# Another order of the field pairs: three fields loaded twice, six rows done in two parts

## What was changed

Three fields are loaded twice instead of five, and eight are early instead of seven, which leaves thirteen between. The six lowest of those have two rows each: first one with the eight early fields, then one with the other fields between. Loads of the first rows are issued 21 pairs ahead of their row instead of 10, the others 7 pairs ahead. A joined piece takes the free pair of pages that has been free longest, instead of the first in the list of free pages.

```diff
-TWICE = 5
-EARLY = 7
+TWICE = 3
+EARLY = 8
+
+LATE = 6
...
-X_AHEAD = 10
+
+X_AHEAD_EARLY = 21
+X_AHEAD = 7
...
-        rows += [(i, list(early) + list(range(i + 1, fields - EARLY)), 1) for i in reversed(between)]
+        rows += [(i, list(early) + list(between)[i + 1 - TWICE:], 1) for i in reversed(between[LATE:])]
+        rows += [(i, list(early), 1) for i in reversed(between[:LATE])]
+        rows += [(i, list(between)[i + 1 - TWICE:], 1) for i in reversed(between[:LATE])]
         rows += [(i, list(between), 2) for i in reversed(twice)]
...
-        for r, (i, _, nth) in enumerate(rows[1:], 1):
-            loads[max(0, self.first[r] - X_AHEAD)].append((i, nth))
+        known = {(fields - 2, 1)}
+        for r, (i, _, nth) in enumerate(rows):
+            ahead = X_AHEAD_EARLY if r < EARLY - 1 + TWICE else X_AHEAD
+            if (i, nth) not in known:
+                loads[max(0, self.first[r] - ahead)].append((i, nth))
+                known.add((i, nth))
...
                 low = [k for k in free if k % 2 == 0 and k + 1 in free]
+                low.sort(key=lambda k: max(free_since[k], free_since[k + 1]))
```

## The computation

```python
pairs = np.array(list(itertools.combinations(range(F), 2)), dtype=np.int32)
pi, pj = (pairs[:, 0], pairs[:, 1])
xi = x[:, pi, :]
xj = x[:, pj, :]
p = jnp.einsum('bpe,pef->bpf', xi, W) * xj
```

## Baseline

| | before |
|---|---|
| median of three runs | 823.13 us (822.73 to 824.14) |
| profiled execution, its own time | 823.88 us |
| its span in the trace | 822.0 us |
| TensorE busy | 769.5 us (94%) |
| VectorE busy | 680.1 us (83%) |
| GpSimd busy | 245.6 us (30%) |
| ScalarE busy | 150.4 us (18%) |
| results stored | 289.41 MB |
| single stores of 1024 KB, issue to landing | 13.9 us (51 of them) |
| joined stores of 2048 KB, issue to landing | 18.5 us (112 of them) |

### One profiled run, no edit

One profiled execution on the slowest core, in us unless ns is written; L12 is line 12 of the kernel. 1 busy time (PEld: TensorE's weight loads), 2 busy tenths in 40 slices (PEclk: granted clock), 3 DMA queues, 4 the chain that ended last, 5 costly groups with the idle time before them and its releaser, 6 DMA issues.

```text
span 822.0 us, 9195 instructions
## 1 busy us (share of the span) xinstructions
PE 769.5 (94%) x3312; PEld 623.6 (76%) x3312; DVE 680.1 (83%) x582; ACT 150.4 (18%) x389; POOL 245.6 (30%) x364
## 2 busy tenths in 40 slices
PE   4999999999999979997999999998989999999991
PEld 3788888888877767776787778776768888888881
DVE  2999999989988877895888788896969989989992
ACT  3332222112222112120212121110201221221200
POOL 6553333223333132231313131231311331322310
PEclk9999999999999999999999999999999999999996
DMA  8899999999999999999999999999979999999997
GB/s 348 316 427 424 426 426 429 428 427 427 426 427 427 430 430 425 425 430 427 408 412 429 415 421 421 420 401 389 407 283 399 425 430 427 426 428 427 426 431 322
DMA packets 38637, 338.51 MB, mean 412 GB/s; under 512 B 4288, under 2 KB 4288, under 8 KB 14144
## 3 DMA queue, kind: packets, MB, share of 16 engines
q1 hardware_dynamic: 25776, 296.50, 85.6%
q10 hardware_dynamic: 12816, 41.42, 12.8%
HBM read 48.50 MB, written 289.41 MB: 411 GB/s over the span
## 4 chain that ended last, share of the span: by engine, by line
PE 49%; DMA 36%; DVE 9%; issue 2%; POOL 1%; SPq 0%; ACT 0%; DVEq 0%; ACTq 0%
DMA out_dram<-pages 35%; PE prod_ps L273 16%; PE prod_ps L274 16%; PE prod_ps L275 16%; DVE pages L370 8%; DMA pages<-x_dram 1%; DVE x_lo L345 1%; POOL x_lo L237 1%; DVE pages L375 0%; SPq L194 0%; ACT x_hi L314 0%; SPq L184 0%; DVEq L147 0%; POOL w_lo L229 0%; SPq L188 0%
## 5 line engine op out<-in xcount | busy, mean ns | idle before, releaser
L370 DVE TENSOR_TENSOR pages<-prod_ps,pages 128x1024 f32<-128x1024 f32 x550 | 645.7, 1217 | 99.6 <-DMA out_dram<-pages 72.1
L273 PE MATMUL prod_ps<-x_hi,w_hi 128*128 128x512 f32 x1104 | 436.3, 395 | 36.0 <-DVE pages L370 19.0
L274 PE MATMUL prod_ps<-x_lo,w_hi 128*128 128x512 f32 x1104 | 433.7, 393 | 0.0
L275 PE MATMUL prod_ps<-x_hi,w_lo 128*128 128x512 f32 x1104 | 433.6, 393 | 0.0
L229 POOL TENSOR_TENSOR w_lo<-w_sb,w_hi 128x128 fp32r<-128x128 f32 x276 | 131.3, 476 | 521.2 <-ACT w_hi L301 515.2
L273 PEld LDWEIGHTS prod_ps<-x_hi,w_hi 128*128 128x128 f32 x1104 | 209.2, 190 | 95.1 <-issue 33.5
L275 PEld LDWEIGHTS prod_ps<-x_hi,w_lo 128*128 128x128 f32 x1104 | 209.4, 190 | 44.5
L274 PEld LDWEIGHTS prod_ps<-x_lo,w_hi 128*128 128x128 f32 x1104 | 209.1, 189 | 41.9
L301 ACT CAST w_hi<-w_sb 128x128 fp32r<-128x128 f32 x276 | 82.1, 299 | 621.1 <-PE prod_ps L275 611.6
L237 POOL TENSOR_TENSOR x_lo<-pages,x_hi 128x512 fp32r<-128x512 f32 x84 | 115.3, 1375 | 25.8 <-ACT x_hi L314 23.1
L314 ACT CAST x_hi<-pages 128x512 fp32r<-128x512 f32 x112 | 69.1, 622 | 20.0 <-PE prod_ps L275 9.3
## 6 DMA issues: line engine op xcount, KB each, us to landing
out_dram<-pages SPq DMA_DIRECT2D x112, 2048.0 KB, 18.5
out_dram<-pages SPq DMA_DIRECT2D x51, 1024.0 KB, 13.9
pages<-x_dram ACTq DMA_DIRECT2D x23, 1024.0 KB, 12.8
w_sb<-w_dram ACTq DMA_DIRECT2D x66, 256.0 KB, 10.2
pages<-x_dram SPq DMA_DIRECT2D x5, 1024.0 KB, 11.7
pages<-x_dram SPq DMA_DIRECT2D x4, 256.0 KB, 4.1
out_dram<-pages SPq DMA_DIRECT2D x4, 256.0 KB, 14.2
w_sb<-w_dram SPq DMA_DIRECT2D x3, 256.0 KB, 7.5
```

Of the source, the lines that this page charges most:

```text
L273: nc.tensor.matmul(prods[:, cols(b)], hi[:], x_hi[g % X_SLOTS][:], start=True, stop=False)
L274: nc.tensor.matmul(prods[:, cols(b)], hi[:], x_lo[g % X_SLOTS][:], start=False, stop=False)
L275: nc.tensor.matmul(prods[:, cols(b)], lo[:], x_hi[g % X_SLOTS][:], start=False, stop=True).then_inc(prod_ready, 1)
L370: nc.vector.tensor_tensor(page[k][:, half], prod_ps[q % 2][:, half], src[:, half], ALU.mult).then_inc(piece_done, 1)
```

## Timing with the edit

Run time went down by 0.51%.

The changed kernel takes 819.32 us (median of five runs, 818.95 to 819.66) against 823.46 us before: a ratio of 0.9949, 95% interval 0.9934 to 0.9963. It is faster by 4.1 us, where 10 us had been forecast. The profiled execution's span went from 822.0 to 817.2 us.

A forecast was written before the change was run, and what follows sets the result against it. Transfers were taken to bound most of the kernel, with TensorE's limit close behind 640 us. 823 - 5 - 3 - 4 + 3 + 2 = 816, less 3 for fewer waits: 813 us, range 804 to 822.

The forecast's parts named there:

- the charge of 3 us for the shortage of pages: First parts: about eight pairs with only three pages left for results, where five were the fewest before; 3 us more.
- the 3 us promised for fewer waits elsewhere: Across the kernel: pages chosen by rest throughout mean fewer waits, worth another 3 us.
- Two fewer loads, 4.9 us: Transfers: two loads of 1.05 MB are removed, 4.9 us less at 428 GB/s.
- The hole at the start, 3 us: At 20 to 30 us: more and earlier early loads fill the hole where DMA moved 278 GB/s, worth 3 us.
- The sort gives back 4 us of the gap near 606 us: At 600 to 620 us: sorting by rest takes a pair that left long ago, 4 of 7 us back.
- TensorE bound behind that, 2 us: Second parts, 57 pairs without loads: bound by TensorE at 2.71 us a pair, not 2.60; 2 us less gained.
- More rows cost next to nothing: Four extra rows: next to no cost, since four row changes lie in the full TensorE stretch.
- The way to a slower kernel that the prediction named: Three to five pages, 24 pairs: store round trips exposed, 1 us a pair, ending at 832 us; chance of slower 0.10.

## Afterwards

### Why the prediction missed

The forecast was 813 us, 10 us gained; 819.32 us was measured, 4.1 us gained. The main cause of the measured outcome: the loads of the first rows, issued up to 21 pairs ahead, fill a hole in the transfers near 25 us and bring nearly the whole gain, and the new order of rows gives back what it saves, most of it in a shortage of pages. With the old order put back and the early loads kept, the kernel takes 819.87 us, a ratio to before of 0.9948, the same as the change's 0.9949; with the new order and the loads late as before, it takes 822.76 us, 0.9986. The step of the forecast that failed most is the charge of 3 us for the shortage of pages; the 3 us promised for fewer waits elsewhere failed whole. Point by point:

- **Two fewer loads, 4.9 us.** Right as bytes: 336.41 MB instead of 338.51. As time they were paid for again: the transfers lost 31.1 us in gaps before and 31.2 us after, against 428 GB/s.
- **The hole at the start, 3 us.** Right: at 20 to 30 us the rate went from 278 to 431 GB/s, and the first 60 us lose 4.2 us less.
- **The sort gives back 4 us of the gap near 606 us.** The step that gave the sort as the reason failed. The sort alone on the kernel before took 824.03 us (ratio 0.9998, 0.9988 to 1.0007), with a wait of 5.78 us still there. The gap did vanish (600 to 620 us ran at 271 GB/s before, and behind 540 us VectorE now waits for no store), but through the new order: where joined stores begin again, an untouched pair of pages left by early fields stands first, with the sort or without it. I had read a list of pages as if its sort key knew which stores had landed.
- **Three pages for results instead of five, 3 us.** This is the term that sank the sum. The mechanism was right and the size was not: 380 to 540 us, where six rows are done with the early fields alone, loses 9.8 us more than before. I had charged for about eight pairs with three pages, from the 392 GB/s of the kernel before at five to six. But the shortage lasts for three rows of eight pairs: with six pages the transfers run at 422 GB/s, with five, four and three at 380, 370 and 371, and these three rows lose 3.1, 3.7 and 3.6 us against 428. The kernel before had lost about 3.5 us at 560 to 600 us, mostly with five pages (391 GB/s); set against that, the net charge is an estimated 6 us. When four fields gave up their pages before these rows, with the same bytes but most stores joined, the last three took 23.6 to 25.3 us instead of 27 and the kernel 812.51 us.
- **TensorE bound behind that, 2 us.** Right in kind, too small. The second parts, 57 pairs without loads, run from 543 to 698 us: at 550 to 698 us TensorE is busy 148.00 of 148.00 us and the transfers run at 412 GB/s, 5.5 us lost against 428; behind 698 us they run at 428. TensorE works without a pause from about 530 us on, so it cannot catch up what the shortage held back. Without the third matmul in the last 96 pairs the kernel took 814.68 us.
- **Fewer waits elsewhere, 3 us.** Wrong: 60 to 380 us loses 0.7 us before and after. No row had shown a wait there that the choice of pages would take away.
- **More rows cost next to nothing.** Right: TensorE is busy 140.00 of 140.00 us at 640 to 780 us with the row changes in it.

In sum, by stage: -4.9 for bytes, -4.2 in the first 60 us, +9.8 at 380 to 540 us (pages), -6.6 at 540 to 640 us (the old gap and the old stretch with five pages gone, most of the TensorE-bound pairs come in), +2.0 at 640 to 780 us (the rest of those pairs), -0.9 at the end give -4.8 us, the difference of the two spans. The way to a slower kernel that the prediction named, round trips of stores laid open by few pages over 24 pairs, was the one at work, at 0.5 us a pair (27.2 against 23.3 us for a row's eight pairs and one load at 428 GB/s) and not at 1. Its end at 832 us comes out only if the 3 us for pages and the 2 us for TensorE are taken out of the sum again, which the prediction does not say.

Why few pages hurt: a page is out of use from the first of VectorE's two multiplies until its store has landed. At 410 to 525 us VectorE waits 25 times for a store, 30.1 us in all; with four more pages free throughout, and most stores joined, 8 times and 12.0 us.

The Trainium skill ("DMA: Bandwidth & Descriptors", Anatomy of one DMA — SWDGE (gpsimd) path) puts a fixed cost of about 2 us on each transfer issued by GpSimd, most of it the wait until the last byte is confirmed. The transfers here are issued by SyncE and ScalarE, which that section does not measure; in the trace bytes are not all here either: four loads of 256 KB at the start land 4.0 us after their issue (median), and the bytes of one take 0.6 us at 428 GB/s.

The Trainium skill ("TensorE: Matmul & The Clock Gate", Back-to-back issue gap) gives about 216 ns (518 cycles) as the isolated gap of a matmul of 512 columns at the full clock, and about 131 ns in a sustained stream of weight loads and matmuls. Here such a stream took 226 ns a matmul (140.00 us for 619) at a granted clock of 1.00; the measurement decides, and it puts a pair at 2.71 us, just above the 2.60 us of its transfers.

### What to carry to other kernels

When buffers are shared between resident operands and results, count the buffers left for results pair by pair, and price the whole stretch with few of them, not its tightest point alone: here six pages still ran at 422 GB/s, five fell to 380, and three were hardly worse than five, so the length of the shortage, 24 pairs and not eight, made the loss. Bytes saved are time saved only if no new gap opens, so add up the gaps by stage, before and after, against the full rate; the sum shows at once whether a saving was eaten. A sort by age of buffers must count from the landing of the last store, or a buffer with nothing in flight can lose a tie.

### What was not expected of the hardware

- **The transfers end unevenly.** In the kernel with both edits (more pages in the first parts, no third matmul in the last 96 pairs) the transfers fall from over 400 GB/s to 25 GB/s within about 3 us and stay there for some 9 us until the end. 428 / 16 is 26.8 GB/s and the DMA share there is 0.06, one sixteenth, so this looks like one of the 16 DMA engines finishing its share alone; the trace does not name the engine, and why it lags was not tried. A like tail is there in the other kernels, shorter: the changed kernel moves 14 GB/s in its last 2 us. This tail may be what kept the two edits from showing their full worth; no run takes it away.
- **A full DMA share is not a full rate.** At 500 to 505 us of the changed kernel, just after a field load was issued, the share is 0.98 and the rate 280 GB/s; at 60 to 380 us, with field loads among many stores, it is 1.01 and 427. Loads seem to cost rate only where few stores are queued. That, and why, was not tried.

```profile
500.00:505.00 5.00, 4.14 (x19) 3.13 (x18) 2.35 (x2) 0.60 (x2) 0.92 (x2) 1.00 0.98 280
```

- **A queue can run dry where no engine waits.** Where joined stores begin again in the changed kernel (545 to 550 us), the first joined store is issued only when two results are done, and the rate is 242 GB/s for 5 us, 2.2 us lost, while TensorE and VectorE are busy throughout:

```profile
545.00:550.00 5.00, 5.00 (x24) 4.12 (x23) 5.00 (x5) 0.60 (x2) 1.36 (x4) 1.00 0.63 242
```
